# Pass 0 of a four-layer graph network: adding scatters placed at every second gather from turn 36 on

## The chip, the cores and the metric

One Trainium2 chip, of which the kernel uses one core. The metric is device microseconds for one execution of the whole program. In what follows PE is the matrix engine, DVE the vector engine, ACT the scalar engine, POOL the GpSimd engine and SP the sync engine, which issues most of the plain transfers.

## The reference

Four graph layers over the same 12500 nodes and 212500 edges, each added to a residual. What matters here is the first of them, and its first aggregation:

```python
for i in range(L):                                  # L = 3
    h_in = h
    xw = h @ W[i]
    msg = edge_weight[:, None] * xw[edge_src]
    agg = jax.ops.segment_sum(msg, edge_dst, num_segments=n) + b[i]
    ...
```

All the layers aggregate over edges that are sorted by destination: rows of a node table are gathered by `src`, weighted, and summed into their destination `dst`. The first three passes (0, 1, 2) belong to this loop.

## The kernel before, in words

**Chunks and turns.** The edges are cut into 1664 chunks of 128 edges, and these into 104 turns of K = 16 chunks. For a chunk POOL issues an indirect transfer, the *gather* (L650), that fetches 128 rows of the node table from HBM into a slot of `gathered` (a ring of 16 slots). DVE builds a weighted one-hot matrix of the destinations (`build_onehot`, L1142), six chunks ahead (LEAD), into a ring of 8. PE multiplies the two (`sum_chunk`, L1635) into one of four windows of PSUM, and DVE adds the window to `agg` (`add_window`, L1156). ACT copies the indices of the next turn into `idx` (L722).

**Two ways for an edge.** In passes 1 to 5 only 70 turns (POOL_TURNS) go the way of the gather. The edges of the other 34 turns (DENSE_TURNS), 544 chunks, are put once into a dense matrix in HBM, `a_d`, whose cell (source, destination) holds the summed weights, and in those passes PE multiplies by blocks of that matrix. Pass 0 builds the matrix: it gathers all 104 turns itself and, beside that, adds the weights into the cells.

**Building the matrix.** SP zeroes `a_d` at the start with nine transfers of 25088 KB (semaphore `filled`). For each of the 544 chunks POOL issues an indirect transfer with an add, the *scatter* (L674), from `sc_val` to the cells named in `sc_idx`. Two edges of one chunk can mean the same cell, so the chunk is first made free of duplicates. For a cell column (one of the 544) PE transposes the keys (`turn_keys`, L1731), DVE compares all pairs twice (`compare`, L1312 and L1313), and PE sums weights of equal keys and counts earlier equals (`sum_same`, L1740 and L1741). When the 16 of a *unit* are done, DVE writes indices and values of all 16 (`place`, L1321 to L1324) into one of two buffers and raises `put_ready` twice. A scatter adds to cells that the one before may also touch, so POOL waits before each for the landing of the one before (`a_done`). POOL waits for `put_ready` at a turn's start, ahead of its first gather.

**Order of the work.** It is written out by hand, engine by engine; the semaphores hold the engines together. On POOL (`turn` in `gather_pass`, L654) turns 0 to 69 of pass 0 are gathers alone, each waiting for `summed` of the chunk 16 before; then it waits for `filled`; in turns 70 to 103 each gather is followed by a scatter:

```python
gather(q, x, k)
if u is not None:
    if not (isinstance(u, int) and u == 0 and k == 0):
        pool.wait_ge(a_done, 16 * (u * K + k))
        settle(pool)
    pool.indirect_dma_start(cells, ...)
```

On DVE and PE (`first_turn`, L1326 and L1744) unit u is compared beside the gathers of the turn ahead of its scatters, one cell column beside each of the 16 chunks, and `place` stands at the end of that turn. Beside each chunk DVE and PE also count nodes (`count`, L1280 and L1281; `count_step`, L1714).

**After pass 0** ACT takes a square root of the degrees, `bn_stage(0)` follows, ACT waits for the last `a_done`, and SP starts loading `a_d` for pass 1.

Of the kernel before, what the change touches and what calls it, by code (L numbers as in the profile page):

```python
# [22 lines left out]
K = 16  # L23
TURNS = -(-N_EDGES // (K * P))
# [26 lines left out]
FILLS = 2 * PAIRS + 1  # L51
ENTRY = P * 2 * COLS
HIST_RING = 4
LEAD = 6
ONEHOTS = 8
COUNTED = 12
# [48 lines left out]
def turns(eng, n, peel=1, tail=0):  # L105

    for t in range(peel):
        yield t
    with eng.Fori(peel, n - tail) as t:
        yield t  # L110
    for t in range(n - tail, n):
        yield t
# [41 lines left out]
def build(nc, a):  # L154
# [3 lines left out]
    with ctx:  # L158
# [467 lines left out]
        @block.gpsimd  # L626
        def _(pool):
            own = Own(pool, pool_own)
            pool.iota(iota[:], [[1, P]], base=0, channel_multiplier=0,
                      allow_small_or_imprecise_dtypes=True).then_inc(consts, 1)  # L630
            pool.iota(iota_p[:], [[0, 1]], base=0, channel_multiplier=1,
                      allow_small_or_imprecise_dtypes=True).then_inc(consts, 1)
            own.link(pool.memset(ident[:], 0.0))
            own.link(pool.affine_select(ident[:], ident[:], [[-1, P]], ALU.not_equal, 1.0, base=0, channel_multiplier=1))
            pool.memset(zeros_b[:], 0.0).then_inc(consts, 1)
            pool.memset(zero_rows[:], 0.0).then_inc(consts, 1)

            pool.wait_ge(dve_setup, 2)
            pool.memset(zeros, 0.0).then_inc(zeros_made, 1)
            pool.memset(agg[:, NP:NW], 0.0).then_inc(zero_done, 1)  # L640
            pool.wait_ge(mask_stored, 16)

            def clear(f, width):
                for i in range(STEPS):
                    pool.wait_ge(z_ready, f * STEPS + i + 1)
                    pool.memset(agg[0:width, i * SC:(i + 1) * SC], 0.0).then_inc(zero_done, 1)

            def gather(q, x, k):
                table = table128 if PASS_WIDTH[q] == 128 else table64
                pool.indirect_dma_start(gathered[:, k, 0:PASS_WIDTH[q]], None, table,  # L650
                                        bass.IndirectOffsetOnAxis(ap=idx[:, x, k:k + 1], axis=0))\
                    .then_inc(gathered_s[k], 16)

            def gather_pass(q):  # L654

                for h in range(2):
                    pool.wait_ge(stored[h], 16 * (stored_at(STAGE_OF[q]) + STEPS // 2))
                def turn(t, x, u=None):
                    g = TURN0(q) + t
                    pool.wait_ge(idx_ready, g + 1)  # L660
                    if u is not None:
                        pool.wait_ge(put_ready, 2 * u + 2)
                    for k in range(K):
                        if not (q == 0 and isinstance(t, int) and t == 0):

                            pool.wait_ge(summed, g * K + k - K + 1)
                            settle(pool)
                        gather(q, x, k)
                        if u is not None:

                            if not (isinstance(u, int) and u == 0 and k == 0):
                                pool.wait_ge(a_done, 16 * (u * K + k))
                                settle(pool)
                            pool.indirect_dma_start(cells, bass.IndirectOffsetOnAxis(ap=sc_idx[x][:, k:k + 1], axis=0),  # L674
                                                    sc_val[x][:, k:k + 1], None, compute_op=ALU.add)\
                                .then_inc(a_done, 16)

                if q == 0:
                    for j in turns(pool, POOL_TURNS // 2):
                        for x in range(2):  # L680
                            turn(2 * j + x, x)
                    pool.wait_ge(filled, 16 * FILLS)
                    for j in turns(pool, DENSE_TURNS // 2):
                        for x in range(2):
                            turn(POOL_TURNS + 2 * j + x, x, 2 * j + x)
                else:
                    for j in turns(pool, PASS_TURNS[q] // 2, peel=0):
                        for x in range(2):
                            turn(2 * j + x, x)

            cells = a_d.rearrange("(n o) -> n o", o=1)
            for f in range(len(STAGES)):
                if f in ZERO_STAGES:
                    clear(f, 128 if f == 10 else 64)
                if f in PASS_AFTER and PASS_AFTER[f] < 7:
                    gather_pass(PASS_AFTER[f])
                if f == 10:
                    for h in range(2):
                        pool.wait_ge(stored[h], 16 * stored_at(12))
                    pool.wait_ge(summed, PASS0(7))  # L700
                    for t in turns(pool, TURNS):
                        for g in range(2):
                            c = 2 * t + g
                            if isinstance(t, int):
                                pool.wait_ge(idx_ready, TURN0(7) + 1)
                            else:

                                pool.wait_ge(idx_ready, TURN0(7) + c)
                                settle(pool)
                            for k in range(GROUP):  # L710
                                gather(7, 0, g * GROUP + k)
# [232 lines left out]
        def _(dve):  # L944
# [378 lines left out]
                dve.tensor_tensor(sc_idx[x], a_idx[:, bass.ds(u * K, K)], sc_m, ALU.bitwise_xor).then_inc(put_ready, 1)  # L1323
                dve.tensor_copy(sc_val[x], totals).then_inc(put_ready, 1)  # L1324

            def first_turn(t, u=None, x=None):  # L1326
                if u is not None:
                    dve.tensor_copy(key_now[x], keys[:, bass.ds(u * K, K)]).then_inc(keys_made, 1)
                    dve.wait_ge(keys_made, u + 1)
                count = counts(src_i, t * K, t * K, K)  # L1330

                def step(k):
                    count(k)
                    if u is not None:
                        compare(u, x, k)

                aggregate(0, t, {k: (lambda k=k: step(k)) for k in range(K)})
                if u is not None:
                    place(u, x)

            dve.sem_inc(dense_added, 1)
            make_cells()
# [1 line left out]
            for h in range(2):  # L1344
                dve.wait_ge(stored[h], 16 * stored_at(1))
            first_onehots(0)
            for t in own.turns(POOL_TURNS - 1, 3):
                first_turn(t)
            first_turn(POOL_TURNS - 1, 0, 0)
            for j in own.turns(DENSE_TURNS // 2 - 1, 10, peel=0):  # L1350
                first_turn(POOL_TURNS + 2 * j, 2 * j + 1, 1)
                first_turn(POOL_TURNS + 2 * j + 1, 2 * j + 2, 0)
            first_turn(TURNS - 2, DENSE_TURNS - 1, 1)
            first_turn(TURNS - 1)
            dve.wait_ge(hist_closed, 1)
            link(dve.tensor_scalar(deg[:, 0, :], hist, 1.0, None, ALU.add))
            dve.tensor_scalar(deg[:, 1, :], hist, 1.0, 1.0, ALU.max, ALU.add).then_inc(deg_sum, 1)
# [196 lines left out]
        def _(pe):  # L1554
# [168 lines left out]
            def turn_keys(u, x, k):  # L1723

                n = u * K + k
                if k == 0:
                    pe.wait_ge(keys_made, u + 1)
                if not (isinstance(n, int) and n < 2):
                    pe.wait_ge(same_ready, n - 1)
                settle(pe)  # L1730
                pe.transpose(key_rows[k % 2], key_now[x][:, k:k + 1].to_broadcast([P, P]), ident[:])\  # L1731
                    .then_inc(key_turned, 1)
# [8 lines left out]
                pe.matmul(befores[:, k:k + 1], same_before[k % 2], ones_b[:, 0:1], start=True, stop=True)\  # L1741
                    .then_inc(same_summed, 1)

            def first_turn(t, u=None, x=None):  # L1744
                for k in range(K):
                    sum_chunk(0, t, k)
                    if k:
                        count_step(t * K, k - 1)
                    if u is not None:
                        turn_keys(u, x, k)  # L1750
                        if k:
                            sum_same(u, k - 1)
                if u is not None:
                    sum_same(u, K - 1)
                count_step(t * K, K - 1)

            node_stage(0)
# [1 line left out]
            pe.wait_ge(z_ready, STEPS)  # L1759
            pe.wait_ge(finished, STEPS)  # L1760
            pe.matmul(hist, zeros_b[:], zeros_b[:, 0:BLOCKS], start=True, stop=False)
            for t in turns(pe, POOL_TURNS - 1):
                first_turn(t)
            first_turn(POOL_TURNS - 1, 0, 0)
            with pe.Fori(0, DENSE_TURNS // 2 - 1) as j:
                first_turn(POOL_TURNS + 2 * j, 2 * j + 1, 1)
                first_turn(POOL_TURNS + 2 * j + 1, 2 * j + 2, 0)
            first_turn(TURNS - 2, DENSE_TURNS - 1, 1)
            first_turn(TURNS - 1)
            pe.matmul(hist, zeros_b[:], zeros_b[:, 0:BLOCKS], start=False, stop=True).then_inc(hist_closed, 1)  # L1770
            node_stage(1)
            for q in (1, 2):
# [191 lines left out]
```

## Time and profile before

| what | value |
|---|---|
| median of three runs | 16477.82 us |
| lowest and highest | 16471.98, 16481.75 us |
| the profiled execution | 16483.96 us |
| its span, first to last instruction | 16481.9 us |
| mean granted clock of TensorE, share of full | 0.893 |
| POOL busy in the span | 11388.8 us (69%) |
| gathers in all passes (L650) | 10592, mean 989 ns |
| scatters (L674) | 544, mean 1577 ns |

The span runs from the first to the last instruction, the profiled execution's own time has 2 us more around it. A row of POOL gives the time of the instruction that issues a transfer, not of the data's way. The number in square brackets behind an instruction of a timeline is the engine's idle time before it and, behind the arrow, what ended it; "issue" means that nothing the profile shows was waited for.

### The profile page before, as it was taken

The page shows a single profiled execution, that of the slowest core. Times are in us where ns is not written, and L with a number is a line of the kernel's source. Part 1 is how long each engine was busy: PE and PEld are TensorE (multiplying, and loading weights), DVE is VectorE, ACT ScalarE, POOL GpSimd, SP SyncE. Part 2 cuts the span into 40 slices and gives each one's busy share as a digit, 9 for nine tenths or more (in the row PEclk, how much of TensorE's full clock was granted, in tenths as well). Part 3 has the DMA queues.
Part 4 walks back from the last instruction along what each step waited for, and adds up shares of the span by engine and source line. Part 5 has one row for each costly group of instructions (what it writes and reads, how often), then busy time and mean ns, then how long its engine had stood idle before and what let it go on. Part 6 is the DMA issues. An engine that isn't in the chain of part 4 may idle for free.

```text
span 16481.9 us, 281541 instructions
## 1 busy us (share of the span) xinstructions
PE 12520.9 (76%) x54826; PEld 6948.6 (42%) x54826; DVE 10474.9 (64%) x32727; ACT 3016.0 (18%) x4249; POOL 11388.8 (69%) x11204
## 2 busy tenths in 40 slices
PE   5666333336988888788888888888566667999998
PEld 3333222223333433444454445334222225777776
DVE  6666333335556555667767775666655556888888
ACT  0000000001000000133323332332222222222222
POOL 5777666666776677467767776777677774777775
PEclk9999999999998899799989997998555556999998
DMA  7811111114664566477767775666111113555564
GB/s 298 337 26 22 9 9 9 9 9 136 187 188 138 173 191 190 108 236 237 235 191 236 240 227 165 197 196 167 34 33 33 33 33 93 153 152 152 152 153 121
DMA packets 1508268, 2269.30 MB, mean 138 GB/s; under 512 B 728651, under 2 KB 932811, under 8 KB 1488940
## 3 DMA queue, kind: packets, MB, share of 16 engines
q1 hardware_dynamic: 1065744, 1740.76, 32.8%
q0 software_dynamic: 417280, 476.00, 14.7%
q10 hardware_dynamic: 24348, 42.84, 0.7%
q8 instruction: 289, 4.73, 0.1%
q14 instruction: 607, 4.97, 0.1%
HBM read 1926.62 MB, written 331.85 MB: 137 GB/s over the span
## 4 chain that ended last, share of the span: by engine, by line
PE 56%; DVE 16%; issue 14%; POOL 6%; DVEq 4%; DMA 4%; ACT 1%; POOLq 0%; SPq 0%; ACTq 0%
PE psum L1651 16%; PE psum L1635 13%; DVE wide L1232 7%; POOL ring L650 5%; PE psum L1808 4%; PE psum L1707 3%; PE psum L1710 3%; PE psum L1714 3%; PE psum L1834 3%; DVE ring L1142 3%; PE psum L1823 2%; DVEq L1159 2%; DVE agg L1156 2%; DMA ring<-table,idx 2%; PE psum L1595 2%
## 5 line engine op out<-in xcount | busy, mean ns | idle before, releaser
L650 POOL DMA_INDIRECT ring<-table,idx x10592 | 10479.0, 989 | 4042.0 <-issue 3052.8
L1635 PE MATMUL psum<-ring 128*64 128x128 f32 (+1 forms) x17856 | 4249.2, 346 | 3058.3 <-issue 1559.7
L1156 DVE TENSOR_TENSOR agg<-psum,agg 64x128 f32 (+1 forms) x10592 | 3000.5, 283 | 3356.9 <-PE psum L1635 2978.7
L1635 PEld LDWEIGHTS psum<-ring 128*64 128x64 f32 (+1 forms) x17856 | 2504.6, 181 | 5536.0 <-issue 4175.2
L1651 PE MATMUL psum<-xn_flat,stage 128*64 128x512 f32 (+3 forms) x8820 | 4066.7, 588 | 7.8 <-DMA xn_flat<-a_d 4.9
L1142 DVE TENSOR_SCALAR ring<-iota,dst_l,weight 128x128 f32<-128x128 f32 x7264 | 2570.1, 355 | 737.6 <-issue 514.6
L1651 PEld LDWEIGHTS psum<-xn_flat,stage 128*64 128x64 f32 (+1 forms) x8820 | 1321.8, 172 | 1347.5 <-issue 1303.0
L722 ACT COPY idx<-src_i 128x16 int32 (+1 forms) x558 | 112.8, 202 | 7098.0 <-PE psum L1635 7041.2
L1232 DVE RECIPROCAL wide<-wide 128x512 f32<-128x512 f32 x416 | 1389.9, 3341 | 0.6
L674 POOL DMA_INDIRECT a_d<-wide x544 | 857.8, 1577 | 536.6 <-DMA a_d<-wide 504.0
L1714 PE MATMUL psum<-hist_hi,stage 128*128 128x98 bf16 x3344 | 798.5, 243 | 408.6 <-DVE hist_hi L1281 395.4
L1312 DVE TENSOR_SCALAR wide<-psum,wide 128x128 f32<-128x128 f32 x544 | 190.4, 350 | 1228.0 <-PE psum L1731 1228.0
L1280 DVE TENSOR_SCALAR stage<-iota_b,hist_f 128x128 bf16<-128x128 bf16 x3344 | 880.9, 263 | 1.4
L1714 PEld LDWEIGHTS psum<-hist_hi,stage 128*128 128x128 bf16 x3344 | 329.7, 100 | 1279.2 <-DVE hist_hi L1281 824.0
L1281 DVE TENSOR_SCALAR hist_hi<-iota_b,hist_f 128x98 bf16<-128x98 bf16 x3344 | 859.2, 257 | 0.0
L804 ACT ACT_TABLE_LOAD x416 | 533.7, 1283 | 1068.9 <-DVE wide L1234 1064.9
L1710 PE MATMUL psum<-wide,blk 128*128 128x512 f32 x832 | 551.1, 749 | 42.3 <-ACT wide L794 36.3
L1707 PE MATMUL psum<-wide,mlp 6*128 6x512 f32 (+1 forms) x832 | 574.7, 778 | 2.9 <-ACT wide L804 1.3
L1142 DVE TENSOR_SCALAR ring<-iota,dst_l 128x128 f32<-128x128 f32 x1664 | 467.7, 281 | 143.5 <-PE psum L1635 134.5
L798 ACT ACT_TABLE_LOAD x415 | 532.4, 1283 | 9.3 <-issue 0.7
L804 ACT ACTIVATE wide<-wide,mlp_b 128x512 f32<-128x512 f32 x416 | 338.2, 813 | 989.1 <-DVE wide L1234 986.6
L1834 PE MATMUL psum<-wide 128*64 128x128 f32 x3328 | 495.6, 283 | 0.0
(249 smaller groups left out, 11880.5 us busy)
## 6 DMA issues: line engine op xcount, KB each, us to landing
xn_flat<-a_d SPq DMA_DIRECT2D x1960, 512.0 KB
a_d<-wide SPq DMA_DIRECT2D x9, 25088.0 KB, 175.7
ring<-table,idx POOLq DMA_INDIRECT x10592
wide<-in_dst_rows SPq DMA_DIRECT2D x208, 512.0 KB
stage<-table SPq DMA_DIRECT2D x490, 128.0 KB
wide<-w_table SPq DMA_DIRECT2D x1664, 32.0 KB
wide<-edge_d SPq DMA_DIRECT2D x208, 256.0 KB
wide<-mask_d SPq DMA_DIRECT2D x416, 128.0 KB
```

Source lines behind the costliest of these rows:

```text
L650: pool.indirect_dma_start(gathered[:, k, 0:PASS_WIDTH[q]], None, table, bass.IndirectOffsetOnAxis(ap=idx[:, x, k:k + 1], axis=0))\
L804: act.activation((e_z, e_out)[par], e_y, ACT.Gelu, bias=mlp_b[:, par, 2:3], scale=mlp_b[:, par, 1:2]).then_inc(e_act, 1)
L1142: dve.tensor_scalar(onehot[:, k % ONEHOTS, :], iota[:], dst_l[:, bass.ds(col, 1)], scale, ALU.is_equal, ALU.mult).then_inc(onehot_ready, 1)
L1156: dve.tensor_tensor(to, (window3[k % 2] if q == 7 else window[k % 4])[0:w], to, ALU.add).then_inc(added, 1)
L1232: own.step(dve.reciprocal(e_sd, e_sd))
L1280: dve.tensor_scalar(hist_lo[:, k % HIST_RING, :], iota_b[:], hist_f[:, 0, k:k + 1], None, ALU.is_equal)
L1635: pe.matmul(window[k % 4][0:w], gathered[:, k, 0:w], onehot[:, k % ONEHOTS, :], start=True, stop=True)\
L1651: last = pe.matmul(dense[x][0:w, 0:cols], t_ring(job % SLOTS, w)[:, j, :], a_ring[:, e % SLOTS, j, 0:cols], start=job == 0 and j == 0, sto ...
L1707: pe.matmul(e_prod, w, x, start=True, stop=True).then_inc(e_mm, 1)
L1710: pe.matmul(e_var, blk[:], e_sq, start=True, stop=True).then_inc(e_mm, 1)
L1714: pe.matmul(hist, hist_lo[:, k % HIST_RING, :], hist_hi[:, k % HIST_RING, :], start=False, stop=False)\
L1834: last = pe.matmul(to, w1_win[:, h * GROUP + k, :], spread[:, 4 * s + j, :], start=False, stop=k == GROUP - 1, skip_group_check=True)
```

## The change

**POOL.** PUT_TURN is 104 - 2 x 34 = 36. Turns 0 to 35 are gathers alone; the wait for `filled` stands before turn 36; in turns 36 to 103 a scatter follows each odd k, so 8 to a turn, and a unit of 16 cell columns takes two turns (`part` 0 and 1). `put_ready` is waited for at each turn's start as before, with the unit's number.

**DVE and PE.** Unit u is compared in the first 8 chunks of each of two turns, the two before its scatters, and `place` moves from the end of a turn to chunk 10 of the second turn, ahead of that chunk's `add_window`. The keys of a unit are copied at the start of its first turn. The loops now hold four turns instead of two.

```diff
+PUT_TURN = TURNS - 2 * DENSE_TURNS
+QUADS = DENSE_TURNS // 2
...
                         gather(q, x, k)
-                        if u is not None:
-
-                            if not (isinstance(u, int) and u == 0 and k == 0):
-                                pool.wait_ge(a_done, 16 * (u * K + k))
+                        if u is not None and k % 2 == 1:
+
+                            cell = part * K // 2 + k // 2
+                            if not (isinstance(u, int) and u == 0 and cell == 0):
+                                pool.wait_ge(a_done, 16 * (u * K + cell))
                                 settle(pool)
-                            pool.indirect_dma_start(cells, bass.IndirectOffsetOnAxis(ap=sc_idx[x][:, k:k + 1], axis=0),
-                                                    sc_val[x][:, k:k + 1], None, compute_op=ALU.add)\
+                            pool.indirect_dma_start(cells,
+                                                    bass.IndirectOffsetOnAxis(ap=sc_idx[y][:, cell:cell + 1], axis=0),
+                                                    sc_val[y][:, cell:cell + 1], None, compute_op=ALU.add)\
                                 .then_inc(a_done, 16)
...
                 if q == 0:
-                    for j in turns(pool, POOL_TURNS // 2):
+                    for j in turns(pool, PUT_TURN // 2):
                         for x in range(2):
                             turn(2 * j + x, x)
                     pool.wait_ge(filled, 16 * FILLS)
-                    for j in turns(pool, DENSE_TURNS // 2):
-                        for x in range(2):
-                            turn(POOL_TURNS + 2 * j + x, x, 2 * j + x)
+                    for i in turns(pool, QUADS):
+                        for r in range(4):
+                            turn(PUT_TURN + 4 * i + r, r % 2, 2 * i + r // 2, r // 2, r % 2)
...
-            def first_turn(t, u=None, x=None):
-                if u is not None:
-                    dve.tensor_copy(key_now[x], keys[:, bass.ds(u * K, K)]).then_inc(keys_made, 1)
+            def first_turn(t, u=None, y=None, part=0):
+                if u is not None and part == 0:
+                    dve.tensor_copy(key_now[y], keys[:, bass.ds(u * K, K)]).then_inc(keys_made, 1)
                     dve.wait_ge(keys_made, u + 1)
                 count = counts(src_i, t * K, t * K, K)
 
                 def step(k):
                     count(k)
-                    if u is not None:
-                        compare(u, x, k)
+                    if u is not None and k < K // 2:
+                        compare(u, y, part * K // 2 + k)
+                    if u is not None and part == 1 and k == K // 2 + 2:
+                        place(u, y)
 
                 aggregate(0, t, {k: (lambda k=k: step(k)) for k in range(K)})
-                if u is not None:
-                    place(u, x)
...
                     if u is not None:
-                        turn_keys(u, x, k)
-                        if k:
-                            sum_same(u, k - 1)
-                if u is not None:
-                    sum_same(u, K - 1)
+                        cell = part * K // 2 + k
+                        if k < K // 2:
+                            turn_keys(u, y, cell)
+                        if 0 < k <= K // 2:
+                            sum_same(u, cell - 1)
                 count_step(t * K, K - 1)
```

POOL inside the loop of pass 0 with scatters, at a turn's start, before (L650 the gather, L674 the scatter, the others its waits and register steps):

```order
L662 ISA [waits idx_ready]
L666 ISA [waits put_ready]
L650 DMA ring<-table,idx 128x64 [waits summed]
L672 ISA
L674 DMA a_d<-wide 57933824x1 [waits a_done]
L666 REGISTER_ALU
L650 DMA ring<-table,idx 128x64 [waits summed]
L672 ISA
L674 DMA a_d<-wide 57933824x1 [waits a_done]
L666 REGISTER_ALU
```
The same place in the changed kernel, where L652 is the gather and L677 the scatter:

```order
L664 ISA [waits idx_ready]
L668 ISA [waits put_ready]
L652 DMA ring<-table,idx 128x64 [waits summed]
L668 REGISTER_ALU
L652 DMA ring<-table,idx 128x64 [waits summed]
L675 ISA
L677 DMA a_d<-wide 57933824x1 [waits a_done]
L668 REGISTER_ALU
L652 DMA ring<-table,idx 128x64 [waits summed]
L668 REGISTER_ALU
L652 DMA ring<-table,idx 128x64 [waits summed]
L675 ISA
```
Two gathers now stand ahead of each scatter; the waits are of the same kinds.

DVE inside its loop, at the last comparison of a unit and the placing, before (L1313 compares, L1156 adds a window, L1321 to L1324 place, L1328 copies the next unit's keys):

```order
L1313 SCALAR_TENSOR_TENSOR wide<-psum,wide 128x128
L1156 ISA [waits added,summed]
L1156 TENSOR_TENSOR agg<-psum,agg 64x128
L1320 ISA [waits same_summed]
L1321 TENSOR_SCALAR wide<-psum 128x16 [waits a_done]
L133 REGISTER_ALU
L1322 ISA [waits dve_own]
L1322 TENSOR_TENSOR wide<-wide 128x16
L133 REGISTER_ALU
L1323 ISA [waits dve_own]
L1323 TENSOR_TENSOR wide<-wide 128x16
L1324 COPY wide<-psum 128x16
```
The same in the changed kernel (L1284 and L1285 count, L1325 to L1328 place, L1160 adds a window):

```order
L1284 TENSOR_SCALAR stage<-iota_b,hist_f 128x128 [waits hist_used]
L1285 TENSOR_SCALAR hist_hi<-iota_b,hist_f 128x98
L1324 ISA [waits same_summed]
L1325 TENSOR_SCALAR wide<-psum 128x16 [waits a_done]
L135 REGISTER_ALU
L1326 ISA [waits dve_own]
L1326 TENSOR_TENSOR wide<-wide 128x16
L135 REGISTER_ALU
L1327 ISA [waits dve_own]
L1327 TENSOR_TENSOR wide<-wide 128x16
L1328 COPY wide<-psum 128x16
L1160 ISA [waits added,summed]
```
Before, the placing closes a turn, and the last comparison stands one window ahead of it. Now it stands between the count and the window of chunk 10: chunks 8 and 9, without a comparison, lie between the last comparison and it, and six windows of the same turn follow it.

## Rows read from the trace of the kernel before

**Rows 1.** The page: span and busy time of each engine.

```profile
span 16481.9 us, 281541 instructions
...
PE 12520.9 (76%) x54826; PEld 6948.6 (42%) x54826; DVE 10474.9 (64%) x32727; ACT 3016.0 (18%) x4249; POOL 11388.8 (69%) x11204
```

**Rows 2.** The busy table of pass 0, plain stretch and stretch with scatters.

```profile
core 0: us, PE busy (x) PEld busy (x) DVE busy (x) ACT busy (x) POOL busy (x), PEclk, DMA share, GB/s
145.00:1562.00 1417.00, 950.26 (x3394) 439.80 (x3394) 969.46 (x4713) 14.05 (x69) 1075.84 (x1120) 1.00 0.51 189
1569.00:3771.00 2202.00, 736.43 (x3745) 511.83 (x3745) 791.62 (x3493) 6.72 (x33) 1394.58 (x1088) 1.00 0.15 9
```

**Rows 3.** POOL's timeline, first gather and end of the plain stretch (start, duration, idle before).

```profile
145.15 1.10 POOL L650 DMA_INDIRECT ring<-table,idx  x1 [8.23 <-issue]
...
1561.26 0.96 POOL L650 DMA_INDIRECT ring<-table,idx  x1 [0.30 <-issue]
1569.49 0.94 POOL L650 DMA_INDIRECT ring<-table,idx  x1 [7.27 <-issue]
1570.74 1.61 POOL L674 DMA_INDIRECT a_d<-wide  x1 [0.30 <-issue]
```

**Rows 4.** Groups of instructions, 1000 to 1500 us, plain (busy, mean | idle before).

```profile
line engine op names shapes xcount | busy us, mean ns | idle before us <-releasers
...
L650 POOL DMA_INDIRECT ring<-table,idx x396 | 380.5, 961 | 120.7 <-issue 113.1 <-PE psum L1635 7.6
...
L1142 DVE TENSOR_SCALAR ring<-iota,dst_l,weight 128x128 f32<-128x128 f32 x397 | 132.7, 334 | 36.7 <-issue 27.9 <-PE psum L1635 8.8
```

**Rows 5.** POOL's timeline, one turn's end and the next turn's start.

```profile
2018.15 0.98 POOL L650 DMA_INDIRECT ring<-table,idx  x1 [0.31 <-issue]
2020.13 1.58 POOL L674 DMA_INDIRECT a_d<-wide  x1 [1.00 <-DMA a_d<-wide]
2025.12 0.98 POOL L650 DMA_INDIRECT ring<-table,idx  x1 [3.41 <-DVE wide L1324]
2026.41 1.58 POOL L674 DMA_INDIRECT a_d<-wide  x1 [0.30 <-issue]
2030.32 1.57 POOL L674 DMA_INDIRECT a_d<-wide  x1 [1.05 <-DMA a_d<-wide]
2032.20 0.99 POOL L650 DMA_INDIRECT ring<-table,idx  x1 [0.30 <-issue]
2034.09 1.58 POOL L674 DMA_INDIRECT a_d<-wide  x1 [0.90 <-DMA a_d<-wide]
```

**Rows 6.** Groups of instructions, 1700 to 3700 us, with scatters.

```profile
L674 POOL DMA_INDIRECT a_d<-wide x495 | 780.5, 1577 | 485.8 <-DMA a_d<-wide 456.7 <-issue 29.1
L650 POOL DMA_INDIRECT ring<-table,idx x495 | 488.4, 987 | 248.6 <-issue 141.5 <-DVE wide L1324 107.1
```

**Rows 7.** POOL's timeline, the last scatter of pass 0.

```profile
3769.14 1.57 POOL L674 DMA_INDIRECT a_d<-wide  x1 [0.88 <-DMA a_d<-wide]
```

**Rows 8.** Who waited for whom, POOL, 1700 to 3700 us (total, times, longest).

```profile
POOL a_d L674 <- issue: 29.1, 43, 1.9
```

**Rows 9.** DVE's timeline, the last copy of a placing, first and later turn.

```profile
1568.44 0.17 DVE L1324 COPY wide<-psum 128x16 f32<-128x16 f32 x1
...
2024.06 0.17 DVE L1324 COPY wide<-psum 128x16 f32<-128x16 f32 x1
```

**Rows 10.** PE's timeline, two chunks with comparisons at plain pace.

```profile
1562.68 0.69 PE L1635 MATMUL psum<-ring 128*64 128x128 f32 x2
...
1563.97 0.47 PE L1635 MATMUL psum<-ring 128*64 128x128 f32 x1
```

**Rows 11.** The busy table at the end of the fill (GB/s last).

```profile
740.00:760.00 20.00, 13.52 (x50) 6.22 (x49) 13.36 (x68) 0.20 (x1) 15.32 (x16) 1.00 0.54 206
760.00:780.00 20.00, 15.67 (x58) 7.27 (x56) 15.90 (x82) 0.20 (x1) 15.23 (x16) 1.00 0.14 26
```

**Rows 12.** PE's timeline, the product of the gather that started at 2018.15.

```profile
2020.67 0.66 PE L1635 MATMUL psum<-ring 128*64 128x128 f32 x2 [2.43 <-issue]
```

More of the change, by code:

```diff
@@ L657, in gather_pass, with turn @@
                     pool.wait_ge(stored[h], 16 * (stored_at(STAGE_OF[q]) + STEPS // 2))
-                def turn(t, x, u=None):
+                def turn(t, x, u=None, y=None, part=0):
                     g = TURN0(q) + t
@@ L1346, in _ @@
             first_onehots(0)
-            for t in own.turns(POOL_TURNS - 1, 3):
+            for t in own.turns(PUT_TURN - 2, 3):
                 first_turn(t)
[L1349 to L1354, printed above, removed]
+            for r in range(2):
+                first_turn(PUT_TURN - 2 + r, 0, 0, r)
+            for i in own.turns(QUADS - 1, 16, peel=0):
+                for r in range(4):
+                    first_turn(PUT_TURN + 4 * i + r, 2 * i + 1 + r // 2, 1 - r // 2, r % 2)
+            for r in range(2):
+                first_turn(TURNS - 4 + r, DENSE_TURNS - 1, 1, r)
+            for r in range(2):
+                first_turn(TURNS - 2 + r)
             dve.wait_ge(hist_closed, 1)
@@ L1742, in sum_same, with first_turn @@
                     .then_inc(same_summed, 1)
-            def first_turn(t, u=None, x=None):
+            def first_turn(t, u=None, y=None, part=0):
                 for k in range(K):
@@ L1761, in _ @@
             pe.matmul(hist, zeros_b[:], zeros_b[:, 0:BLOCKS], start=True, stop=False)
-            for t in turns(pe, POOL_TURNS - 1):
+            for t in turns(pe, PUT_TURN - 2):
                 first_turn(t)
[L1764 to L1769, printed above, removed]
+            for r in range(2):
+                first_turn(PUT_TURN - 2 + r, 0, 0, r)
+            with pe.Fori(0, QUADS - 1) as i:
+                for r in range(4):
+                    first_turn(PUT_TURN + 4 * i + r, 2 * i + 1 + r // 2, 1 - r // 2, r % 2)
+            for r in range(2):
+                first_turn(TURNS - 4 + r, DENSE_TURNS - 1, 1, r)
+            for r in range(2):
+                first_turn(TURNS - 2 + r)
             pe.matmul(hist, zeros_b[:], zeros_b[:, 0:BLOCKS], start=False, stop=True).then_inc(hist_closed, 1)
```

## The prediction

> **What bounds the kernel now.** I read the page first [rows 1]: POOL is busy for 69% of the span and PE for 76%, so neither explains the whole, and the question has to be asked of pass 0 alone, the only part that the change touches. The busy table over its two stretches [rows 2] shows how different they are. In the plain stretch, 70 turns of 16 gathers, POOL is busy 1075.8 of 1417 us. In the stretch with scatters, 34 turns, PE is busy 736 and DVE 792 of 2202 us, and POOL 1395: nothing is near full, so something is waited for. The TensorE clock is granted at 1.00 in both (2.4 GHz).
>
> The POOL timeline says how each stretch ticks. In the plain stretch the first gather starts at 145.15 and the 1120th at 1561.26 [rows 3]: 1416.11 / 1119 = 1.2655 us a gather, made of 0.961 us of work and 120.7 / 396 = 0.305 us before each, of which nearly all is issue [rows 4]. POOL never waits longer there: it is the pace itself, and a turn takes 20.25 us. With scatters the order is gather, scatter, gather, scatter [rows 5]: scatter at 2030.32, gather at 2032.20, scatter at 2034.09. A scatter keeps POOL for 1.577 us and the gather after it for 0.987 us [rows 6], and then POOL stands still for about a microsecond until the scatter before has landed: 456.7 us in the 2000 us from 1700 to 3700. Scatter to scatter that makes 3.77 to 3.91 us in these rows; I take 3.91, the upper one. Each turn adds a stop: the last scatter of a turn starts at 2020.13 and the next gather only at 2025.12, 3.41 us late, released by the copy of L1324 [rows 5], because the cells of the next turn are compared beside the last gathers of this one. In the window this stop costs 107.1 us [rows 6]. The last scatter starts at 3769.14 [rows 7] and ends at 3770.71, so pass 0 holds POOL from 145.15 for 3625.6 us. Everything else of the span, 12711 us behind it, I leave as it is: no instruction there changes.
>
> **The change, part by part.** Counts first: 1664 gathers and 544 scatters stay. Gathers that stand alone fall from 1120 to 576 (turns 0 to 35), and the 1088 gathers of the last 68 turns now stand two to a scatter.
>
> *Plain turns.* 576 x 1.2655 = 728.9 us.
>
> *A cell, which is now gather, gather, scatter.* POOL's own work is 1.577 (scatter) + 0.987 (gather behind a scatter) + 0.961 (gather behind a gather) + 3 x 0.305 (issue) = 4.44 us [rows 4, 6]. The next scatter is ready to start 4.44 us after the one before; its wait for the landing was over at about 3.91. So the stop for the landing is covered by the second gather, with 0.5 us to spare, and POOL's issue becomes the pace. 544 x 4.44 = 2415 us. Landings that come late do not spoil this: the waits put down to issue, 29.1 us in 43 times [rows 8], hold 31 first scatters of turns at 0.30 us and 12 others at some 1.65 us; a scatter that could start no sooner than 1.577 + 0.30 + 0.987 + 1.65 = 4.51 us after its forerunner is 0.07 us late, a microsecond in all. How the landing behaves with two gathers ahead of it no row shows. Its bounds are 3.9 us (gathers don't hold it up, as in rows 5) and 3.91 + 1.27 = 5.2 us (the second gather adds all of its own slot; gathers land at least that often in the plain stretch, so a queued one can't hold the queue for longer). I take the lower, since the same gather stands directly ahead of the scatter in both orders. The Trainium skill (DMA: Bandwidth & Descriptors, section on queues, rings and completion order) says that a completion count lands only after all earlier writes of that DMA engine. By that rule a scatter's landing includes both gathers ahead; with the upper bound the sum would be 544 x 5.18 instead of 544 x 4.44. The trace agrees with the rule only as far as it can: one gather stands ahead of each scatter there.
>
> *The stop at each turn.* Now the values of a unit of 16 cells are placed at chunk 10 of the second of its two turns, 6 chunks before the gather that waits for them. In the trace the placing ended 2024.23 - 2018.15 = 6.1 us after the start of the last gather of its turn [rows 5, 9]. Six chunks of the new order are three cells, 13.3 us (the pieces of order that stand with the change show both places). The stop goes, with 7 us to spare, 34 x 3.4 us = 116 us less; this is inside the sum, since I add nothing for it. At the first one, where turns 34 and 35 run at plain pace, six chunks are 6 x 1.2655 = 7.6 us, and the lag read there is 1568.61 - 1561.26 = 7.35 us [rows 3, 9]. It replaces a stop of 7.27 us [rows 3]; I put 0 for it, 1 us at most.
>
> *PE and DVE.* The comparisons (two DVE operations, the transpose, two sums on PE) are the same 544 but stand in half of the chunks of twice the turns. Where they ran at plain pace, PE took a chunk with its comparison every 1563.97 - 1562.68 = 1.29 us [rows 10]; the new order brings a chunk every 2.2 us. Both engines stay under the cover of POOL's pace. Without that cover a comparison would cost what it adds to DVE's 0.87 us a chunk (969 / 1120, rows 2), 544 x 0.42 = 228 us, but 1.29 is below 2.2 by far.
>
> *The wait for the fill.* POOL's wait for the nine zeroing transfers moves from turn 70 to turn 36, that is to 145 + 729 = 874 us. The transfers are over by 760: from 760 on the queues move 26 GB/s, against 206 in the 20 us before [rows 11]. 114 us to spare, so nothing.
>
> *DVE beside denser descriptors.* 544 plain gathers more, at 0.87 us of DVE each, in the second stretch, make (792 + 471) / 2415 = 52% of it busy, not 36%. Gathers took 961 ns beside DVE at 69% and 987 beside 36% [rows 2, 4, 6], so there is no stretch to see; its bounds are nothing and one DVE operation (0.334 us, L1142) for each scatter, 182 us. I take nothing. The Trainium skill (SBUF — State Buffer, section on who interferes with whom) has a rule against this change: some DVE operations lock the port pair that GpSimd needs, whichever starts first, and the other blocks. By the upper bound the sum would be 2597 us, not 2415, for the cells. The durations of the gathers speak against it.
>
> **Sum.** 728.9 + 2415 = 3143.9 against 3625.6: 481.7 us less. The profiled execution took 16484.0 us, 6 us above the median of 16477.8; against the median the forecast is 16477.8 - 481.7 = **15996 us**. Its own range: with both gathers at the 0.94 us of a short one [rows 3] it would be 544 x 0.068 = 37 us lower, 15959; with 0.1 us more for each cell 54 higher, 16050.
>
> **Rivals.** 0.2% of the time, 33 us, is what can be told from no change.
>
> 1. *The stop at the turn remains* (0.05): the placing is late in spite of its six chunks, say because DVE falls behind in the half with the comparisons. 34 x 3.4 = 116 us come back: 16112. Against it stand the 7 us to spare.
> 2. *DVE's operations stretch the scatters* (0.04): up to 182 us, 16178. Against it: gathers grow no longer where DVE is busier [rows 4, 6]. The rule on the port pair (the Trainium skill, SBUF — State Buffer, who interferes with whom) would have this outcome.
> 3. *Landings wait for both gathers* (0.07): 544 x (5.18 - 4.44) = 403 us come back, 16399, still 79 us faster. For it: no row has two gathers ahead. Against it: the first of the two starts 2.5 us ahead of the scatter, and that is how long after a gather's start its product begins on PE [rows 5, 12]. The Trainium skill's rule on completion counts (DMA: Bandwidth & Descriptors, queues, rings and completion order) would have this outcome.
> 4. *Slower* (0.03): the queue serves gather and scatter one after the other, so that each gather ahead adds its full time to land, some 2.5 us [rows 5, 12], to 3.91. The cell takes 6.4 us, pass 0 728.9 + 544 x 6.4 = 4210, and the kernel 16477.8 + 585 = 17062. It turns to slower where a cell takes more than (3625.6 - 728.9) / 544 = 5.32 us. Against it: 1120 gathers in a row went at 1.2655 us each, and so never took 2.5 us of the queue.
> 5. *The change doesn't do what it says* (0.01): the wait for the fill or a wait on a counter binds in turns 36 to 70, and the time stays near 16478.
>
> The forecast keeps 0.80. **Range** 15955 to 16115: it holds the forecast's own range and rival 1, and leaves out 0.15. **Chances**: faster by over 0.2% 0.80 + 0.05 + 0.04 + 0.07 = 0.96; within 0.2% 0.01; slower 0.03.
>
> **What the new profile would show.** POOL's rows read gather, gather, scatter with 0.30 us before each and no wait for a_d; first scatter near 877 us, last near 3287; POOL's busy share from 874 to 3289 about 79%; no gap ahead of the first gather of a turn; PE and DVE idle for the gathers. I am wrong in the landing if waits on a_d remain in any number, in the placing if gathers wait for the copy of the totals, in the cover if DVE or PE show no idle time, and in the rest if what lies behind pass 0 is no longer 12711 us.

## The result and the profile after

The changed kernel takes 16027.76 us (median of four runs, 16019.8 to 16032.19), the kernel before 16475.82 us beside it: 448 us less, a ratio of 0.9727 (95% interval 0.971 to 0.9744). The forecast was 15996 us, 32 us lower than what came. The profiled span fell from 16481.9 to 16026.8 us, by 455.1, and pass 0 alone gives that: its last scatter now ends at 3315.70 instead of 3770.71 [rows 7], 455.0 us earlier. Behind it 12711.1 us are left, where 12711.2 stood.

The busy table of the changed kernel over its two stretches of pass 0 (columns as in rows 2):

```profile
core 0: us, PE busy (x) PEld busy (x) DVE busy (x) ACT busy (x) POOL busy (x), PEclk, DMA share, GB/s
145.00:876.00 731.00, 490.89 (x1789) 232.52 (x1790) 499.72 (x2462) 7.13 (x35) 555.08 (x578) 1.00 0.85 341
876.00:3316.00 2440.00, 1201.57 (x5380) 724.30 (x5380) 1280.98 (x5773) 13.87 (x68) 1937.05 (x1631) 1.00 0.17 15
```

POOL is busy for 1937 / 2440 = 79% of the stretch with scatters, against 63% before (1395 / 2202, rows 2); the rest is its 0.30 us of issue ahead of each instruction. DVE is at 52%, PE at 49%, and the clock stays at 1.00.

POOL's timeline inside that stretch, to be read beside rows 5, then the end of the pass:

```profile
2027.70 1.62 POOL L677 DMA_INDIRECT a_d<-wide  x1 [0.30 <-issue]
2029.62 0.99 POOL L652 DMA_INDIRECT ring<-table,idx  x1 [0.30 <-issue]
2030.91 0.95 POOL L652 DMA_INDIRECT ring<-table,idx  x1 [0.30 <-DMA a_d<-wide]
2032.17 1.62 POOL L677 DMA_INDIRECT a_d<-wide  x1 [0.30 <-issue]
...
3314.08 1.62 POOL L677 DMA_INDIRECT a_d<-wide  x1 [0.30 <-issue]
```

Scatter to scatter is 4.47 us, with 0.30 us ahead of every instruction. The idle microsecond ahead of the scatter [rows 5] is gone. One thing in these rows is a trap. The second gather carries "DMA a_d<-wide" as its releaser, and the view of waits from the first scatter to the end of the pass, 877 to 3316 us (total, times, longest), adds that up:

```profile
POOL a_d L677 <- issue: 166.6, 540, 0.6
POOL ring L652 <- DMA a_d<-wide: 156.7, 514, 0.3
POOL ring L652 <- issue: 152.3, 500, 0.3
POOL ring L652 <- PE psum L1642: 22.0, 72, 0.3
POOL a_d L677 <- DMA a_d<-wide: 5.1, 4, 1.5
```

514 waits with none longer than 0.3 us are no waits for a landing: a gather does not depend on a scatter, and the landing merely falls into the 0.3 us of issue that stands there anyway. The waits named after a landing that are real are the four of the last row, 5.1 us in all; before, the scatter waited 456.7 us for landings in a window of 2000 us [rows 6]. The longest column tells the two apart.

The profile's own time from a scatter's start to its landing, before (L674) and in the changed kernel (L677):

```profile
DMA to landing us min/median/max: 2.9/3.0/4.3
DMA to landing us min/median/max: 2.9/3.1/4.8
```

A scatter that waits does not start at that moment: in the kernel before, it starts 0.83 us (median) behind the landing of the one ahead, which makes the 3.9 us of rows 5. So where this document says that a landing takes 3.9 us, it means the time from a scatter's start to the earliest start of the next one, landing and restart together. The four real waits belong to landings of 4.3 to 4.8 us. Ten more scatters started 1.65 us behind a landing of usual length and stood 0.4 to 0.6 us, with "issue" as the reason; what held them no row shows.

The number that moved most against the forecast is the scatter's own duration (minimum, median, maximum in ns, first and last start):

```profile
L677 POOL DMA_INDIRECT a_d<-wide x544: 1613/1617/1687, 877.0 to 3314.1; - x182
```

It was 1577 ns [rows 6].

The first boundary, where the plain pace meets the scatters: DVE's last copy of the first placing, then POOL's first two gathers of turn 36 and its first scatter.

```profile
871.49 0.17 DVE L1328 COPY wide<-psum 128x16 f32<-128x16 f32 x1
...
874.50 0.94 POOL L652 DMA_INDIRECT ring<-table,idx  x1 [0.30 <-issue]
875.75 0.99 POOL L652 DMA_INDIRECT ring<-table,idx  x1 [0.30 <-issue]
877.03 1.61 POOL L677 DMA_INDIRECT a_d<-wide  x1 [0.30 <-issue]
```

The placing was done at 871.66, 2.84 us ahead of the gather that waits for it. The 7.27 us of rows 3 are gone.

### The profile page after: what moved, and what is told of

It is laid out like the page before. It is cut to its first block, busy times and chain, and to the rows that moved or that the text cites. A ratio compares the mean times of both kernels' runs of the same rounds, so it can differ in the third digit from the quotient of the medians.

```text
span 16026.8 us, 281228 instructions
## 1 busy us (share of the span) xinstructions
PE 12511.8 (78%) x54826; PEld 6935.1 (43%) x54826; DVE 10490.6 (65%) x32727; ACT 3016.4 (19%) x4249; POOL 11438.3 (71%) x11204
## 4 chain that ended last, share of the span: by engine, by line
PE 53%; DVE 14%; DMA 11%; issue 11%; POOL 6%; DVEq 4%; ACT 1%; POOLq 0%; SPq 0%; ACTq 0%
PE psum L1658 16%; PE psum L1642 11%; DMA a_d<-wide 9%; DVE wide L1236 7%; POOL ring L652 6%; PE psum L1818 4%; PE psum L1714 3%; PE psum L1717 3%; PE psum L1844 3%; PE psum L1833 3%; DVEq L1163 2%; PE psum L1721 2%; DVE agg L1160 2%; PE psum L1602 2%; DVE ring L1146 2%
## 5 line engine op out<-in xcount | busy, mean ns | idle before, releaser
L652 POOL DMA_INDIRECT ring<-table,idx x10592 | 10505.9, 992 | 3900.5 <-issue 2888.8
L1160 DVE TENSOR_TENSOR agg<-psum,agg 64x128 f32 (+1 forms) x10592 | 3001.0, 283 | 3818.1 <-PE psum L1642 3439.3
L1146 DVE TENSOR_SCALAR ring<-iota,dst_l,weight 128x128 f32<-128x128 f32 x7264 | 2534.9, 350 | 748.6 <-issue 498.9
L677 POOL DMA_INDIRECT a_d<-wide x544 | 880.5, 1619 | 171.7 <-issue 166.6
L1284 DVE TENSOR_SCALAR stage<-iota_b,hist_f 128x128 bf16<-128x128 bf16 x3344 | 894.5, 268 | 0.0
L1285 DVE TENSOR_SCALAR hist_hi<-iota_b,hist_f 128x98 bf16<-128x98 bf16 x3344 | 893.7, 267 | 0.0
L798 ACT ACTIVATE wide<-psum,centred 128x512 f32<-128x512 f32 x416 | 285.8, 687 | 898.0 <-PE psum L1714 891.7
```

The lines of the kernel that those rows point to most:

```text
L1146: dve.tensor_scalar(onehot[:, k % ONEHOTS, :], iota[:], dst_l[:, bass.ds(col, 1)], scale, ALU.is_equal, ALU.mult).then_inc(onehot_ready, 1)
L1160: dve.tensor_tensor(to, (window3[k % 2] if q == 7 else window[k % 4])[0:w], to, ALU.add).then_inc(added, 1)
L1284: dve.tensor_scalar(hist_lo[:, k % HIST_RING, :], iota_b[:], hist_f[:, 0, k:k + 1], None, ALU.is_equal)
L1285: dve.tensor_scalar(hist_hi[:, k % HIST_RING, :], iota_b[:, 0:BLOCKS], hist_f[:, 1, k:k + 1], None, ALU.is_equal).then_inc(hist_ready, 1)
```

## The experiments

Durations and intervals of all the scatters of a kernel are means over all of them in its trace. Two things were in doubt: which part of the change brings what, and where the 40 ns of a scatter come from. Times are medians; the kernel before took 16461.3 us beside the first four and 16475.9 us beside the last three. The part behind pass 0, which no edit touches, took from 12699.3 to 12724.1 us in the traces, so a difference of 20 us between two medians says little by itself; such a difference is read from the end of the last scatter and from the rows.

**Placing late.** What the lead of six chunks is worth.

```diff
-                    if u is not None and part == 1 and k == K // 2 + 2:
-                        place(u, y)
 
                 aggregate(0, t, {k: (lambda k=k: step(k)) for k in range(K)})
+                if u is not None and part == 1:
+                    place(u, y)
```

> The changed kernel, but the placing stands at the end of the second turn again, not at its chunk 10. Theory A (six chunks of lead are what removed the stop at a turn): a stop of about 2 us returns at each of the 34 units, a little shorter than the 3.4 us of before since no comparison stands right ahead of the placing; +70 us (40 to 116), 16100 us. Theory B (spreading the comparisons to the first halves was enough, the lead is not needed): no stop, 16028 us.

Measured: 16109.6 us (ratio 0.9785, 0.9768 to 0.9801). POOL's timeline at a unit's start:

```profile
2061.29 1.62 POOL L677 DMA_INDIRECT a_d<-wide  x1 [0.30 <-issue]
2065.35 0.98 POOL L652 DMA_INDIRECT ring<-table,idx  x1 [2.44 <-DVE wide L1328]
```

A stop of about 2.5 us (median) stands at each unit, 4.08 us at the first; the last scatter ends at 3396.21, 80.5 us later than in the changed kernel, and the time is 82 us above its 16027.8 (96 us, where each is taken against the kernel before beside it). Theory A holds. The stop is shorter than the 3.4 us of rows 5 as said, but by less: I had put 2.

**The early placing alone, a scatter still behind every gather.**

```diff
-                    if u is not None:
-                        compare(u, x, k)
+                    if u is not None and k < K // 2:
+                        compare(u, x, 2 * k)
+                        compare(u, x, 2 * k + 1)
+                    if u is not None and k == K // 2 + 2:
+                        place(u, x)
 
                 aggregate(0, t, {k: (lambda k=k: step(k)) for k in range(K)})
-                if u is not None:
-                    place(u, x)
```

PE's loop has the transposes and sums of two cell columns in the first eight chunks in the same way.

> The kernel before, still with a scatter behind every gather of turns 70 to 103, but with two comparisons to a chunk in the first half of a turn and the placing at chunk 10. Theory A (the wait for the landing sets the cell at 3.91 us, the stop of 3.4 us takes the place of one such wait): the cell stays at 3.9 us, a turn falls from 64.9 to 62.6 us, 34 x 2.3 plus the first stop of 7 us make 87 us less, 16389 us; the other 360 us of the change are then due to the second gather. Theory B (stop and landing add up): 116 to 123 us less, 16355 us. Theory C (it is DVE and PE, not the landing, that set 3.9 us): two comparisons to a chunk make the cell longer in the first half, and the time does not fall.

Measured: 16384.8 us, 76.5 us less than before (ratio 0.9956, 0.994 to 0.9973). Pass 0 ends at 3681.60, 89.1 us earlier than before. POOL's timeline and its groups between 1700 and 3600 us:

```profile
2001.87 0.98 POOL L650 DMA_INDIRECT ring<-table,idx  x1 [0.30 <-issue]
2003.88 1.57 POOL L674 DMA_INDIRECT a_d<-wide  x1 [1.03 <-DMA a_d<-wide]
```

```profile
L674 POOL DMA_INDIRECT a_d<-wide x490 | 773.2, 1578 | 494.0 <-DMA a_d<-wide 458.3 <-issue 33.1 <-PE psum L1636 2.6
L650 POOL DMA_INDIRECT ring<-table,idx x490 | 485.7, 991 | 149.5 <-issue 145.8 <-ACT idx L722 3.7
```

No gather waits for a copy of DVE any more, and each scatter still stands a microsecond for its forerunner: 3.885 us a cell. Only the first stop, 7.06 us, is still there. Theory A holds, theory C falls: with two comparisons to a chunk nothing got slower. So the lead brings 77 to 89 us by itself, and what is left of the 448, some 360 to 370 us, came with the second gather.

**Two scatters at the third and fourth of four gathers.** Whether gathers ahead of a scatter lengthen its landing.

```diff
-                        if u is not None and k % 2 == 1:
+                        if u is not None and k % 4 >= 2:
...
-                            cell = part * K // 2 + k // 2
+                            cell = part * K // 2 + k // 4 * 2 + k % 4 - 2
```

> The changed kernel with as many scatters to a turn, but behind the third and the fourth of four gathers: order gather, gather, gather, scatter, gather, scatter. Theory A (a landing takes what it took before, however many gathers stand ahead): scatter to scatter 3.9 us with one gather between and 5.7 us with three, 9.6 us for two cells where the changed kernel takes 8.97; 272 x 0.65 = 177 us more, 16205 us. Theory B (each gather ahead lengthens the landing by up to its own slot of 1.27 us): 5.2 to 6.4 us with one gather between, 16550 us or more. Theory C (landings were done by 3.2 us and the wait of before was something else): no wait, 16028 us. The durations of the scatter by what stands ahead of it (1.58 us before, 1.62 us now) tell whether the 40 ns come from two gathers in a row: then 1.62 behind three gathers and 1.58 behind one.

Measured: 16195.6 us (ratio 0.9839, 0.9822 to 0.9855), 168 us above the changed kernel; the last scatter ends 163 us later. POOL's timeline:

```profile
2005.24 0.95 POOL L652 DMA_INDIRECT ring<-table,idx  x1 [0.30 <-DMA a_d<-wide]
2006.49 0.94 POOL L652 DMA_INDIRECT ring<-table,idx  x1 [0.30 <-issue]
2007.74 1.67 POOL L677 DMA_INDIRECT a_d<-wide  x1 [0.30 <-issue]
2009.72 0.99 POOL L652 DMA_INDIRECT ring<-table,idx  x1 [0.30 <-issue]
2011.66 1.58 POOL L677 DMA_INDIRECT a_d<-wide  x1 [0.95 <-DMA a_d<-wide]
```

The 272 intervals with one gather between are 3.894 us, the 271 with three 5.684 us. The scatter whose landing is waited for here has three gathers ahead of it, and its landing is over at the same time as before. Theory A holds, B falls, and so does C, though half of it is so: the landing itself stands at 3.05 us (median) in the trace, and yet the next scatter starts only 0.83 us behind it. The durations answer as well: a mean of 1.579 us in those behind one gather, 1.622 us behind three.

**More work on DVE.** Two operations more for each chunk of turns 36 to 103, and by the edit's condition of turns 34 and 35 too:

```diff
+                    if u is not None or isinstance(t, int) and t >= PUT_TURN:
+                        n = t * K + k
+                        dve.wait_ge(hist_used, n - HIST_RING + 1)
+                        for s in range(2):
+                            at = 8000 + 128 * (k % HIST_RING) + 64 * s
+                            dve.tensor_scalar(wide[:, at:at + 64].bitcast(BF16), iota_b[:], hist_f[:, s, k:k + 1], None,
+                                              ALU.is_equal)
                     count(k)
```

> The changed kernel with two more DVE operations of the node count's kind in each chunk of turns 36 to 103, written to spare memory; DVE goes from 52% to some 75% busy there. Theory A (POOL's issue is the pace and DVE does not touch it): scatter 1.62 us, gathers 0.99 and 0.95, cell 4.49 us, 16028 us. Theory B (DVE's operations stretch the scatters, the 40 ns more are their work): the scatter grows again, to 1.66 us or more, and 22 us or more are added. Theory C (DVE has no room left): stops appear, 50 us or more.

Measured: 16037.9 us (ratio 0.9738, 0.9722 to 0.9755), 10 us above the changed kernel, or 25 us where each is taken against the kernel before beside it. Theory B had asked for 22 us or more, so the median does not decide here, and the trace does: the last scatter ends 8.2 us later than in the changed kernel, and 6.3 of these lie ahead of the first scatter; the other 7.6 us of its span lie behind pass 0. The busy row of its stretch with scatters, and POOL's scatters between 1000 and 3200 us:

```profile
884.00:3324.00 2440.00, 1233.38 (x5377) 735.33 (x5376) 1604.24 (x7955) 13.87 (x68) 1936.64 (x1630) 1.00 0.16 15
```

```profile
L677 POOL DMA_INDIRECT a_d<-wide x490 | 792.8, 1618 | 153.1 <-issue 153.1
```

DVE is at 66%, less than the 75% I had put, and the scatter at 1618 ns, the cell at 4.49 us. Only the first boundary felt it: the gather of turn 36 waited 5.07 us. Theory A holds for the stretch, B and C fall.

**Less work on DVE.**

```diff
-                    dve.tensor_scalar(hist_lo[:, k % HIST_RING, :], iota_b[:], hist_f[:, 0, k:k + 1], None, ALU.is_equal)
+                    if not lean:
+                        dve.tensor_scalar(hist_lo[:, k % HIST_RING, :], iota_b[:], hist_f[:, 0, k:k + 1], None,
+                                          ALU.is_equal)
...
-                dve.tensor_scalar(same[k % 2], key_rows[k % 2], key, None, ALU.is_equal)
+                if isinstance(u, int):
+                    dve.tensor_scalar(same[k % 2], key_rows[k % 2], key, None, ALU.is_equal)
...
-                    count(k)
+                    count(k, u is not None and not isinstance(u, int))
```

> The changed kernel without two DVE operations in its loop of turns with scatters: the node count's first comparison (L1284) and the first comparison of keys (L1316). The low half of the histogram and the summed weights of equal keys are left out of the computation there. DVE falls from 52% to about 33% busy in the stretch, less than the 36% of the kernel before. Theory A (the 40 ns come from what stands ahead of the scatter on POOL): scatter 1.62 us, cell 4.49 us, time as the changed kernel's within 0.2%. Theory B (denser DVE work lengthens it): scatter 1.58 us, 22 us less.

Measured: 16025.4 us (ratio 0.9723, 0.9708 to 0.9738). DVE is at 41%, not the 33% I had put, so this is not below the 36% of before; but between 41% and 66% the scatter does not move (same views as for the last):

```profile
876.00:3316.00 2440.00, 1196.56 (x5375) 722.56 (x5374) 1007.27 (x4232) 13.67 (x67) 1936.55 (x1630) 1.00 0.17 15
```

```profile
L677 POOL DMA_INDIRECT a_d<-wide x490 | 792.7, 1618 | 152.3 <-issue 152.3
```

Theory A holds, B falls.

**Two scatters in a row.** A landing with nothing to cover it.

```diff
-                        if u is not None and k % 2 == 1:
+                        for c in range(2 if u is not None and k % 4 == 3 else 0):
 
-                            cell = part * K // 2 + k // 2
+                            cell = part * K // 2 + k // 4 * 2 + c
```

> The changed kernel with two scatters in a row behind every fourth gather, so that one landing of each pair is covered by nothing. Theory A (a landing takes about 3.8 us from the scatter's start, whatever stands between, so the price of an uncovered one is that less POOL's own 1.92 us): two cells take 3.8 + 6.95 = 10.75 us where the changed kernel takes 8.97, 272 x 1.78 = 484 us more, 16510 us, about as slow as the kernel before or a little slower: 10.64 us for two cells is the point from which the change would be a loss. Theory B (each gather between adds to the landing, so without one it is 2.6 us): 9.55 us for two cells, 16185 us. The second scatter stands behind a scatter, the first behind four gathers: 1.62 us for the first.

Measured: 16553.1 us (ratio 1.0043, 1.0028 to 1.0059), slower than the kernel before. POOL's timeline:

```profile
2011.89 1.62 POOL L677 DMA_INDIRECT a_d<-wide  x1 [0.30 <-issue]
2015.79 1.57 POOL L677 DMA_INDIRECT a_d<-wide  x1 [2.28 <-DMA a_d<-wide]
2017.66 1.02 POOL L652 DMA_INDIRECT ring<-table,idx  x1 [0.30 <-issue]
2018.99 0.98 POOL L652 DMA_INDIRECT ring<-table,idx  x1 [0.30 <-DMA a_d<-wide]
2020.27 0.94 POOL L652 DMA_INDIRECT ring<-table,idx  x1 [0.30 <-issue]
```

3.902 us from scatter to scatter with nothing between, 6.987 us with four gathers: 10.89 us for two cells, on the far side of 10.64 and 0.14 us more than Theory A's 10.75. A landing with its restart is the same 3.9 us with no gather or one behind it and with one, three or four ahead; only what covers it changes. Theory A holds, B falls.

**The changed kernel again.**

> The changed kernel again, beside the kernel before and the next two on one chip. The 40 ns more of a scatter and some 4 us of late landings should be there again: cell 4.49 us, 430 to 455 us less than before, ratio 0.973.

Measured: 16024.9 us against 16475.9 (ratio 0.9727, 0.9714 to 0.974). Cell 4.485 us, scatter 1.618 us, and 15 scatters with more than 0.4 us ahead of them. As expected.

## Why the forecast held, step by step

*Pace of the plain turns.* Forecast first scatter near 877 us, measured 877.03.

*The landing.* "Its wait for the landing was over at about 3.91": shown at 3.89 with three gathers ahead and 3.90 without one between. The second gather adds nothing to it, so rivals 3 and 4 fall. The Trainium skill (DMA: Bandwidth & Descriptors, queues, rings and completion order) has the completion count land only after all earlier writes of its DMA engine. It says so of transfers that SP and ACT issue; these are POOL's. By that rule gathers ahead would show if they were still under way. But the product of a gather began 2.5 us after the gather's start [rows 5, 12], so the nearest gather was done some 1.25 us into the scatter, long before the scatter's landing at 3.0 to 3.1 us; that three ahead changed nothing is in keeping with the rule and no test of it.

*The cell.* 4.44 us forecast, 4.488 measured, and this is the step that was mis-sized. The terms, forecast and measured: scatter 1.577 and 1.619; gather behind it 0.987 and 0.992; second gather 0.961 and 0.953; the three gaps 0.915 and 0.914; and 0.01 us for the 14 cells that stretch, 5.7 us in all where the forecast had put "a microsecond". 544 x 0.048 = 26 us, and pass 0 ends 27 us later than forecast (3315.7 against 3289). The scatter's 42 ns are 23 of them. I took its duration from rows where a single gather stands ahead, and never asked whether an instruction that now stands behind two would take the same. Pairs and two in a row show that it doesn't, whatever DVE does. The trace of the kernel before had the answer: the one scatter there with a run of gathers ahead of it, at 1570.74, took 1.61 us [rows 3]. The remaining 5 us of the 32 lie in the choice of executions: the profiled one before was 6 us above its median, the one of the changed kernel 1 us.

*The stop.* It went, as forecast, but its price was wrong as the text put it. "34 x 3.4 us = 116 us less" counts the whole gap, though in a turn's first cell the scatter finds its forerunner landed and has nothing to wait for, so each stop replaces one such wait. The early placing alone saved 76.5 us, 89.1 by the end of the last scatter. The sum did not suffer, as it was made from the new order and not by taking things off the old. Rival 1, at 16112, came near the 16109.6 of the late placing, but by chance: the stop there is 2.5 us long and not 3.4, and it stands on a base 32 us higher than the forecast; all of it is lost, since no landing wait hides behind it.

*PE and DVE under cover, the fill, rival 2.* DVE at 52% as forecast; no wait for the fill; more and less DVE work both leave the stretch where it is. (The gathers of rows 4 ran beside DVE at 68%, not 69: 969 / 1417.) The Trainium skill (SBUF — State Buffer, who interferes with whom) says that some DVE operations and GpSimd lock each other out of a shared port pair. The runs show none of it in the stretch: DVE at 41%, 52% and 66%, scatters of 1618, 1619 and 1618 ns (means from 1000 to 3200 us). The rule names operations in certain modes, and nothing here shows in which mode these run. At the first boundary the margin was small, though larger than the 7.6 - 7.35 = 0.25 us of the forecast: 2.84 us to spare, since the placing, with no comparison right ahead of it, was over 4.7 us after the start of chunk 10's gather and not 7.35; with the two operations more on DVE the gather waited 5.07 us. At the later units 11.5 us were to spare, not 7.

## What to carry to other kernels

Where an instruction waits for the landing of the one before, count the issuing engine's own work between the two: as long as it is shorter than the time to the earliest start of the one that waits (3.9 us here, landing and restart), more independent work up to that point is free. Beyond it the engine's own work and issue are the pace, and no other arrangement tried here was faster. A gap at a boundary is worth what it exceeds the wait that it replaces, so make the sum from the new order instead of adding up the gaps of the old. And where a forecast carries a duration over to a new place, look whether the trace has rows of it with other neighbours, even a single one.

## What the hardware showed unexpectedly

POOL's time for one and the same indirect transfer depends on what it issued before. An adding scatter took 1.573 us (mean) right behind a scatter, 1.577 to 1.579 us behind a scatter and one gather, 1.618 to 1.623 us behind two, three or four gathers. A gather took 0.99 us right behind a single scatter and 0.95 us behind a gather; after two scatters in a row the gathers went 1.02, 0.98, 0.94. Waiting has no part in it that shows: in the kernel before, the 33 scatters that stood behind one gather and did not wait took 1.580 us, and in the changed kernel the 14 that waited took 1.617 us. Nor has DVE between 41% and 66% busy. What it is inside POOL stays open; nothing here shows it.

A scatter of 128 single elements landed 3.0 to 3.1 us (median) after its start in every order, about twice the 1.6 us that POOL shows for it. Where the next one waited for it, it started another 0.83 us later: 3.9 us from start to start. In these 0.83 us the trace has only short semaphore and register steps of POOL; what fills the rest is not shown.
